# Biases of the experts by one product an element, and fewer pairs multiplied by VectorE

## Chip, cores and metric

The kernel runs on all 8 cores of one Trainium2 chip, each with 8 of the 64 batch elements. The metric is the device time of the slowest core, in microseconds (us): 405.87 us before, the median of three runs (404.49 to 406.4).

## What is computed

One transformer block: attention in which each query reads 5 interpolated places of the context for each head, and then a mixture of 8 experts of which each token uses the best 2.

```python
def attention(k, v, q, ...):              # k = v = ctx (120 rows), q = layernorm(x) (256 rows), 16 heads of 16
    K, V, Qp = k @ Wk.T + bk, v @ Wv.T + bv, q @ Wq.T + bq
    off = Qp @ Woff.T + boff                                  # 5 offsets a head and query
    loc_x = jnp.mod(ref + off + loc, sign_lens)
    ix = ((loc_x / (key_len - 1) * 2 - 1 + 1) * key_len - 1) / 2
    sk, sv = ...                                              # K and V interpolated at ix, 0.5 * (w0 * [i0] + w1 * [i0 + 1])
    attn = softmax(einsum('bhqd,bhqkd->bhqk', Qh / sqrt(HD), sk))
    return einsum('bhqk,bhqkd->bhqd', attn, sv) ... @ Wo.T + bo
def ffn(x, ...):
    weights = softmax(x @ W_router.T + b_router)              # all but the 2 largest set to zero
    expert_out = einsum('bsd,eod->bseo', x, W_experts) + b_experts
    return einsum('bseo,bse->bso', expert_out, weights)
x = x + attention(ctx, ctx, layernorm(x), ...)
x = x + ffn(layernorm(x), ...)
```

## The kernel before

Each core works through its 8 elements in a software pipeline: a table gives every stage of every element a moment, and each engine issues its stages in the order of these moments. The interpolation is a product with hat functions of the positions: VectorE makes some of them from PSUM (`bound`), ScalarE the others from rows fetched by DMA (`relu`, `cap`), and TensorE multiplies them by the keys and values (`gather`), 10 pairs an element into two PSUM banks in turn. A pair is read out either by VectorE, which multiplies it by the queries at once (`key_out`, the pairs in FUSED, 7 of 10), or by ScalarE as a copy (`gather_out`), which GpSimd then multiplies (`times_q`, the pairs in PLAIN, 3 of 10). A bank is free for the next pair but one when its pair is read out. The experts of an element are 8 jobs of TensorE, each with 128 tokens by two experts: one product adds the two biases (`pick` by `be_rows`), and six products follow. VectorE (6 jobs, `weigh_job`) or ScalarE (2 jobs) multiplies the results by the gates, and GpSimd adds the sums to the stream.

Of the kernel before, what the change touches and what calls it, by code (L numbers as in the profile page):

```python
# [62 lines left out]
FUSED = (0, 1, 3, 4, 6, 7, 9)  # L63
PLAIN = tuple(m for m in range(PAIRS) if m not in FUSED)
NF, NP = len(FUSED), len(PLAIN)
# [19 lines left out]
def constants():  # L85
# [39 lines left out]
    pick = np.zeros((BIAS_ROWS, NE // EJ, P), np.float32)  # L125
    for n in range(NE // EJ):
        pick[[n, 32 + n, 64 + n], n, :] = 1
# [14 lines left out]
def rows(dram, n):  # L142
# [6 lines left out]
    "norm_stats": -63, "norm": -72.75, "norm_apply": -64, "x_transpose": -58, "xn_t_out": -49.75, "xn_split": -52,  # L149
    "xn_upper": -45, "xn_lower": -64, "offsets": -43, "position_start": -42, "position_turns": -38.25,  # L150
    "position_modulo": -38.25, "position_below": -54, "position_wrap": -37.5, "position": -39, "position_hi": -35.75,
    "position_rest": -34.25, "position_mid": -35, "position_low": -31, "context": -40.25, "context_out": -40.75,
    "keys_values": (-37.25, -36), "differences": -33.5, "queries": (-34.75, -34.25), "queries_out": (-33.75, -31.75),
    "spread": (-27, -26, -24.5, -21, -15.25, -12, -8, -5), "bound": (-26.25, -25, -21, -18, -12, -9.75, -4.75, -3.25),
    "fetch": (-35, -33, -30, -28.25, -24, -22.75, -20.75, -20.5, -17.5, -17.25, -16.5, -14),
    "relu": (-30, -28.5, -24.5, -23, -21.25, -18.75, -18.25, -17.25, -12.5, -12.25, -11, -8.25),
    "cap": (-28.75, -22.75, -20, -19, -19, -18.25, -18, -16.75, -12.5, -10.25, -6.25, -3.75),
    "gather": (-24.75, -24, -18.75, -16.25, -16.25, -11.75, -11.75, -6.5, -5, -0.25), "gather_out": (-18, -8.75, -2.25),
    "times_q": (-4.25, 4.25, 5.5), "load": -40, "store_ix": -37.5, "positions": -29.5, "head_weights": 21.5,
    "load_stream": 34.25, "store": 112.25, "score": (2.75, 3.25, 3.75, 4.25), "soft_top": 4.25, "soft_less": 5.25,  # L160
    "exponentials": 5.5, "soft_total": 10.75, "soft_inverse": 11, "soft_weights": 13.25, "prob_hi": 15.5,
    "prob_rest": 19.25, "prob_mid": 17.25, "prob_low": 22,
    "weights": (25.5, 26.75, 29.25, 30.75, 33.75, 36.75, 39.5, 40, 41.5, 42),
    "times_v": (25.25, 27.5, 29, 30, 35.25, 37.25, 39.5, 40.75, 43.5, 44.25),
    "add_values": (28.5, 30.25, 32, 36.5, 39, 41.25, 44.75, 45.75), "fold": 51.5, "project": (48, 51.75),
    "residual": 44, "finish": 52, "moe_stats": 52.75, "moe_moments": 54.25, "moe_norm": 57.25, "moe_apply": 57.25,
    "moe_transpose": 61.25, "mx_t_out": 64.75, "mx_split": 63.25, "mx_upper": 82.5, "mx_lower": 64, "router": 81.25,
    "logits_add": 67, "logits_max": 69, "logits_less": 70, "moe_exponentials": 70.5, "moe_total": 70.75,
    "moe_inverse": 71.75, "moe_weights": 74.25, "best": 74.75, "chosen": 75, "others": 75.75, "gate": 76.25,
    "expert": (69, 72, 83, 83.75, 85.25, 85.5, 86.25, 91),  # L170
    "weigh_job": (78.5, 78.5, 82.25, 83.25, 86.5, 87.25, 88.75, 91.5), "add_parts": (83.75, 85), "add_experts": 85.5,
    "key_out": (-24.25, -21.25, -12.75, -11.25, -9, -1.75, 0.25),
# [4 lines left out]
        "setup_spread": (-50, -48.25, -45.75, -39.5, -39.5, -39.5, -37.5, -35.25, -30.75, -18.25), "load_first": -58.75,  # L177
        "load_router": -59.25, "load_experts": (-60, -57.75, -43, -38), "load_tables": -19, "setup_parts": -39.25,
        "setup_keep": -59.75, "setup_positions": -57.5, "setup_positions_out": -60, "setup_queries": -48.25,
        "setup_queries_hi": -46.25, "setup_differences": -52, "setup_biases": -51.25,  # L180
        "setup_experts": (-46.25, -39.75, -39, -14.25), "setup_experts_hi": (-42.5, -32.75, -24, -14),
        "setup_experts_lo": (-48.5, -43, -21.75, -17), "norm_stats": -58.25, "norm": -58, "norm_apply": -58,
        "x_transpose": -58.75, "xn_t_out": -60, "xn_split": -53.5, "xn_upper": -56.25, "xn_lower": -53.25,
        "offsets": -57.5, "position_start": -57, "position_turns": -54.25, "position_modulo": -54,
        "position_wrap": -53.25, "position": -47.75, "position_hi": -46.75, "position_rest": -51.5,
        "position_mid": -46.75, "position_low": -51.25, "context": -55.25, "context_out": -59.75,
        "keys_values": (-54.25, -51.75), "differences": -51.75, "queries": (-51, -45.25), "queries_out": (-42.5, -39),
        "spread": (-43.25, -37, -34.25, -30.25, -28.75, -26.5, -24.75, -21.75, -19.75, -17.75),
        "bound": (-42, -39.25, -36.5, -26.75, -26.25, -25.75, -23.5, -19, -18.25, -17),
        "fetch": (-54, -45.25, -42.25, -42.25, -39.75, -38.25, -34.25, -34.25, -30, -29.75),  # L190
        "relu": (-40.5, -36, -32.5, -30, -28.5, -24, -22.25, -19.5, -17.25, -17.25),
        "cap": (-35, -31.5, -31.5, -29.75, -25.75, -22, -20.75, -19, -17, -15.25),
        "gather": (-35.5, -34, -29, -27.5, -26, -24.75, -21.5, -19, -17.75, -13.25),
        "gather_out": (-25.75, -17.5, -14.5), "times_q": (-44, -27.5, -25.5), "store_ix": -58.75, "positions": -47.25,
        "head_weights": -5.5, "load_stream": -3.5, "store": 61, "score": (-11.75, -11.75, -11.75, -11.5),
        "soft_top": -9.75, "soft_less": -9.75, "exponentials": -10, "soft_total": -7.25, "soft_inverse": -6.75,
        "soft_weights": -5.5, "prob_hi": -7.75, "prob_rest": -5.25, "prob_mid": -6.75, "prob_low": -3.5,
        "weights": (-3, -0.5, 3.5, 5, 7.25, 8.75, 11, 15, 15.75, 17),
        "times_v": (-0.75, 2.25, 4.25, 5.5, 7.25, 11, 11.25, 14, 14.75, 16.5),
        "add_values": (-10, -5.5, 0, 3.5, 3.75, 5.5, 8.75, 17.75), "fold": 19, "project": (22.25, 22.5),  # L200
# [202 lines left out]
def program(nc, ins, out_d):  # L403
    (x, ctx, mask_t, wq_il, wq, woff, bq_il, bq_col, boff_col, wkv, bkv, wo, bo, wr, br, we, be, cons_d, setup_d, spread_d,
     weigh_d, pick_d) = ins
    with ExitStack() as es:
# [687 lines left out]
        def _(dve):  # L1094
# [364 lines left out]
            for s in MOMENTS:  # L1459
# [63 lines left out]
                for b, _ in due("gate", s):  # L1523
                    gates(b)
# [341 lines left out]
```

## Time and profile before

| | before |
|---|---|
| median of three runs | 405.87 us (404.49 to 406.4) |
| the profiled execution | 405.87 us |
| span of its slowest core | 404.3 us |
| TensorE (PE) busy | 347.4 us, 86% |
| VectorE (DVE) busy | 329.9 us, 82% |
| ScalarE (ACT) busy | 276.4 us, 68% |
| GpSimd (POOL) busy | 203.7 us, 50% |
| the chain that ended last | PE 54%, issue 15%, DVE 14%, ACT 6%, DMA 5%, POOL 3% |

The span goes from the first to the last instruction of the slowest core. Busy shares are averages over stages that have different limits. Products of TensorE overlap, so the duration of a record is longer than the time that one product adds to a row of them. The chain is followed back from the last instruction; "issue" in it is time in which the engine waited for nothing that the profile shows.

### The profile page before, as it was taken

Reading aid. Unit: us, or ns where it says so; the run is one execution under the profiler, and the core shown is the slowest. Engines: PE = TensorE matmul, PEld = TensorE weight load, DVE = VectorE, ACT = ScalarE, POOL = GpSimd, SP = SyncE. Lnnn points to the kernel's source line nnn. Section 1 sums busy time; section 2 is a strip of 40 time slices with the busy share of each in tenths; the row PEclk is TensorE's granted clock in tenths of the full one; section 3 lists DMA queues with packets and bytes.
Section 4 is the critical chain, followed back from the end, with each engine's and each line's share of the span. In section 5 each row is a group of like instructions: output and inputs, shape, how many; then the busy total and the mean of one; then the engine's idle time right before and its main releaser. Section 6 shows DMA issues by size and latency. Waiting matters only on the chain.

```text
span 404.3 us, 10290 instructions; the slowest of 8 cores (396.8 to 404.3 us)
## 1 busy us (share of the span) xinstructions
PE 347.4 (86%) x3054; PEld 222.0 (55%) x3054; DVE 329.9 (82%) x728; ACT 276.4 (68%) x384; POOL 203.7 (50%) x191
## 2 busy tenths in 40 slices
PE   2436978988888899999999999999989997989794
PEld 2215335544445566665566556656755664756563
DVE  2268889989899899899999969889988787898553
ACT  0117899999699879787969769988999961211110
POOL 2013066425735576295735825791477645648313
PEclk9985899999999999999999999999999998999979
DMA  5446869468556944648566656756666600110000
GB/s 166 137 147 156 320 203 310 155 231 233 185 156 184 240 183 120 212 137 223 167 163 238 199 150 215 221 138 223 196 203 221 205 12 2 38 28 27 1 28 27
DMA packets 29502, 64.69 MB, mean 160 GB/s; under 512 B 6918, under 2 KB 15910, under 8 KB 29448
## 3 DMA queue, kind: packets, MB, share of 16 engines
q1 hardware_dynamic: 28634, 64.01, 51.1%
q8 instruction: 26, 0.43, 0.4%
q14 instruction: 28, 0.23, 0.2%
q10 hardware_dynamic: 814, 0.02, 0.1%
HBM read 60.16 MB, written 2.49 MB: 155 GB/s over the span
## 4 chain that ended last, share of the span: by engine, by line
PE 54%; issue 15%; DVE 14%; ACT 6%; DMA 5%; POOL 3%; ACTq 1%; DVEq 1%; SPq 0%; POOLq 0%
PE expert_ps L1743 14%; PE gather_ps L1581 11%; PE spread_ps L1562 3%; DVE prod_v L1249 3%; PE misc L1636 3%; PE spread_ps L1743 3%; PE misc L1603 3%; PE misc L1679 3%; PE misc L1622 3%; PE expert_ps L1738 3%; PE misc L1695 2%; DMA clip_r<-units_ix 2%; DMA boff_sb<-in_boff_col 2%; DVE gathered L1195 2%; ACT clip_r L921 2%
## 5 line engine op out<-in xcount | busy, mean ns | idle before, releaser
L921 ACT ACTIVATE clip_r<-clip_r,cons 128x1024 f32<-128x1024 f32 x96 | 108.6, 1149 | 4.3 <-DMA clip_r<-units_ix 4.2
L927 ACT ACTIVATE clip_r<-clip_r 128x1024 f32<-128x1024 f32 x96 | 100.1, 1056 | 0.9
L847 POOL TENSOR_TENSOR sum_v<-sum_v,prod_v 128x512 f32<-128x512 f32 x56 | 73.1, 1315 | 32.2 <-DVE prod_v L1249 31.9
L1099 DVE TENSOR_SCALAR clip_d<-spread_ps 128x1024 f32<-128x1024 f32 x64 | 77.9, 1218 | 6.6 <-PE spread_ps L1562 6.4
L1581 PE MATMUL gather_ps<-clip_r,dkv 128*32 128x256 f32 x768 | 57.8, 390 | 5.2 <-ACT clip_r L927 3.7
L839 POOL TENSOR_TENSOR gathered<-gathered,q_x 128x512 f32<-128x512 f32 x24 | 30.8, 1288 | 55.5 <-ACT gathered L938 48.3
L1743 PE MATMUL expert_ps<-we_hi,mx_lo 128*128 128x512 f32 x104 | 52.1, 501 | 0.0
L1562 PE MATMUL spread_ps<-pos,spread 128*128 128x256 bf16 x256 | 39.8, 279 | 8.9 <-DVE clip_d L1099 8.4
L1249 DVE TENSOR_TENSOR prod_v<-misc,gathered 128x512 f32<-128x512 f32 x56 | 38.3, 683 | 7.6 <-PE misc L1603 6.8
L1743 PE MATMUL expert_ps<-we_hi,mx_hi 128*128 128x512 f32 x104 | 42.0, 404 | 0.0
L1743 PE MATMUL expert_ps<-we_lo,mx_hi 128*128 128x512 f32 x104 | 42.0, 404 | 0.0
L1195 DVE TENSOR_TENSOR gathered<-gather_ps,q_x 128x512 f32<-128x512 f32 x56 | 38.1, 680 | 4.1 <-PE gather_ps L1581 3.9
L1368 DVE SCALAR_TENSOR_TENSOR acc<-expert_ps,gate,acc 128x256 f32<-128x256 f32 x68 | 32.6, 481 | 10.4 <-PE expert_ps L1743 5.5
L1581 PE MATMUL gather_ps<-clip_d,dkv 128*32 128x256 f32 x512 | 40.4, 383 | 0.0
L1562 PEld LDWEIGHTS spread_ps<-pos,spread 128*128 128x128 bf16 x256 | 22.2, 100 | 27.8 <-issue 24.7
L1581 PEld LDWEIGHTS gather_ps<-clip_r,dkv 128*32 128x32 f32 x768 | 18.5, 108 | 28.5 <-issue 24.4
L1603 PE MATMUL misc<-pr_part,weigh 128*128 128x256 bf16 x140 | 27.3, 276 | 5.0 <-DVE prod_v L1249 4.0
L861 POOL TENSOR_TENSOR stream<-stream,part 128x512 f32<-128x512 f32 x16 | 20.8, 1302 | 17.1 <-ACT part L1033 16.2
L1581 PEld LDWEIGHTS gather_ps<-clip_d,dkv 128*32 128x32 f32 x512 | 17.7, 111 | 10.5 <-issue 0.8
L1603 PEld LDWEIGHTS misc<-pr_part,weigh 128*128 128x128 bf16 x140 | 9.3, 98 | 24.8 <-issue 24.1
L1743 PEld LDWEIGHTS expert_ps<-we_hi,mx_hi 128*128 128x128 f32 x104 | 20.1, 193 | 4.8
L1743 PEld LDWEIGHTS expert_ps<-we_hi,mx_lo 128*128 128x128 f32 x104 | 20.4, 196 | 3.8 <-issue 0.7
(148 smaller groups left out, 661.7 us busy)
## 6 DMA issues: line engine op xcount, KB each, us to landing
clip_r<-units_ix SPq DMA_DIRECT2D x96, 512.0 KB, 5.0
x_sb<-in_x SPq DMA_DIRECT2D x8, 256.0 KB, 5.8
gathered<-in_we SPq DMA_DIRECT2D x4, 512.0 KB, 9.0
stream<-in_x SPq DMA_DIRECT2D x8, 256.0 KB, 4.8
out<-stream SPq DMA_DIRECT2D x8, 256.0 KB, 3.3
ctx_sb<-in_ctx SPq DMA_DIRECT2D x8, 120.0 KB, 5.5
pr_part<-pr_parts SPq DMA_DIRECT2D x24, 40.0 KB, 1.9
wkv_sb<-in_wkv SPq DMA_DIRECT2D x1, 512.0 KB, 7.4
```

Source lines behind the costliest of these rows:

```text
L839: nc.gpsimd.tensor_tensor(both, both, keyed(b, m), ALU.mult).then_inc(prod_k_done, 1)
L847: nc.gpsimd.tensor_tensor(s, s, prod_v[:, (m - HP) % VB, :], ALU.add).then_inc(sum_v_done[m % HP], 1)
L921: nc.scalar.activation(clip_of(b, u), clip_of(b, u), ACT.Relu, bias=rowc(R_RAMP), scale=-1.0).then_inc(relu_done, 1)
L927: nc.scalar.activation(clip_of(b, u), clip_of(b, u), ACT.Relu, bias=1.0, scale=-1.0).then_inc(cap_done, 1)
L1099: nc.vector.tensor_scalar(clip_of(b, u), spread_ps[:, :], 0.0, 1.0, ALU.max, ALU.min).then_inc(bound_done, 1)
L1195: nc.vector.tensor_tensor(flat(gathered[b.par][:, 2 * m:2 * m + 2, :]), gather_ps[m % 2][:, :], flat(keyed(b, m)), ALU.mult).then_inc(keye ...
L1249: nc.vector.tensor_tensor(into, weights_ps(b, m), flat(gathered[b.par][:, 2 * m:2 * m + 2, :]), ALU.mult).then_inc(prod_v_done, 1)
L1368: nc.vector.scalar_tensor_tensor(acc[:, t, :], product, gate[:, t, e:e + 1], acc[:, t, :], ALU.mult, ALU.add).then_inc(expert_done, 1)
L1562: mm = nc.tensor.matmul(spread_ps[:, j * Q:(j + 1) * Q], spread[:, GH * ROW_UNITS.index(u) + j, :], pos[b.par][:, :], start=True, stop=True)
L1581: mm = nc.tensor.matmul(gather_ps[u // 2 % 2][32 * j:32 * j + 32, u % 2 * Q:(u % 2 + 1) * Q], dkv[b.par][:, 32 * h:32 * h + 32], clip_of(b ...
L1603: mm = nc.tensor.matmul(weights_ps(b, m)[:, u % 2 * Q:(u % 2 + 1) * Q], weigh[:, u % HG, :], pr_part[:, :, u // HG, :], start=True, stop=True)
L1743: mm = nc.tensor.matmul(job_ps(b, j), xs[:, d, t * P:(t + 1) * P], ws[:, d, EJ * c * OUT_D:EJ * (c + 1) * OUT_D], start=False, stop=(n == ...
```

## The change

It has three parts. The bias product of each job is gone (64 on a core). Instead, VectorE splits an element's gates into an upper and a lower part (`gate_split`), TensorE turns them (`gate_turn`), ScalarE copies them out (`gate_out`), one product of the turned gates by the biases gives the weighted biases of all 256 tokens (`gate_bias`), ScalarE copies it out (`bias_out`), and GpSimd adds it to the stream (`add_bias`). For elements 0 to 4 this uses the second expert bank, for elements 5 to 7 the first bank of the pairs. Second, VectorE multiplies 7, 7, 7, 6, 6, 5, 5, 5 of the ten pairs of elements 0 to 7, where it took 7 of each; ScalarE and GpSimd take the rest. Third, nearly every moment in the table of the order is another; the lines of the table are cut here to a few.

```diff
-FUSED = (0, 1, 3, 4, 6, 7, 9)
-PLAIN = tuple(m for m in range(PAIRS) if m not in FUSED)
+FUSED_SETS = {7: (0, 1, 3, 4, 6, 7, 9), 6: (0, 3, 4, 6, 7, 9), 5: (0, 3, 4, 7, 9)}
+FUSED = [FUSED_SETS[n] for n in (7, 7, 7, 6, 6, 5, 5, 5)]
+PLAIN = [tuple(m for m in range(PAIRS) if m not in fused) for fused in FUSED]
...
 # the default moments (elements 0, 1, 2, 4 to 7 have their own, also changed)
-    "expert": (69, 72, 83, 83.75, 85.25, 85.5, 86.25, 91),
+    "gate_split": 84.75, "gate_turn": 101, "gate_out": 100.5, "gate_bias": 101.75, "bias_out": 101.75,
+    "expert": (72.25, 73.25, 79.75, 81.25, 85, 85.5, 86.75, 94),
...
+        def bias_bank(b):
+            return expert_ps[1][:, :] if gathers(b) else gather_ps[0][:, :]
...
+            def add_bias(b):
+                pool.wait_ge(bias_done, b.n + 1)
+                pool.wait_ge(parts_added, EJ * (b.n + 1))
+                s = flat(stream[b.n % XB][:, :, :])
+                nc.gpsimd.tensor_tensor(s, s, flat(bias[:, :, :]), ALU.add).then_inc(bias_added, 1)
...
+            def gate_out(b):
+                act.wait_ge(turn_full, b.n + 1)
+                if b.has(1):
+                    act.wait_ge(bias_full, b.n)
+                nc.scalar.copy(gate_t[:, :], bias_bank(b)[0:BIAS_ROWS, 0:P]).then_inc(turn_done, 1)
+
+            def bias_out(b):
+                act.wait_ge(bias_full, b.n + 1)
+                if b.has(1):
+                    act.wait_ge(bias_added, b.n)
+                nc.scalar.copy(flat(bias[:, :, :]), bias_bank(b)).then_inc(bias_done, 1)
...
+            def gate_split(b):
+                dve.wait_ge(gate_done, b.n + 1)
...
+                both = flat(gate[:, :, :]).rearrange("p (c e) -> p c e", c=1)
+                nc.vector.tensor_scalar(gate_parts[:, 0:2, 0:QT * NE].bitcast(U32), both.broadcast_to([P, 2, QT * NE]).bitcast(U32),
+                                        UPPER, None, ALU.bitwise_and).then_inc(gate_split_done, 1)
+                dve.wait_ge(gate_split_done, 2 * b.n + 1)
+                nc.vector.tensor_tensor(gate_parts[:, 2:3, 0:QT * NE], both, gate_parts[:, 0:1, 0:QT * NE], ALU.subtract
+                                        ).then_inc(gate_split_done, 1)
...
+            def gate_turn(b):
+                pe.wait_ge(gate_split_done, 2 * (b.n + 1))
+                if gathers(b):
+                    job_out(pe, b, last_job(b, 1))
+                else:
+                    pair_out(pe, Batch(B - 1), PAIRS - 2)
+                    pe.wait_ge(bias_done, b.n)
+                nc.tensor.transpose(bias_bank(b)[0:BIAS_ROWS, 0:P], flat(gate_parts[:, :, :]), ident).then_inc(turn_full, 1)
+
+            def gate_bias(b):
+                pe.wait_ge(turn_done, b.n + 1)
...
+                nc.tensor.matmul(bias_bank(b), gate_t[:, :], be_rows[:, :], start=True, stop=True).then_inc(bias_full, 1)
...
             def expert(b, j):
+                if j == 1 and b.has(1):
+                    pe.wait_ge(bias_done, min(b.n, sum(gathers(Batch(n)) for n in range(B))))
...
-                nc.tensor.matmul(job_ps(b, j), pick[:, c, :], be_rows[:, :], start=True, stop=False)
                 n = 0
                 for d in range(DC):
                     for xs, ws in ((mx_lo, we_hi), (mx_hi, we_lo), (mx_hi, we_hi)):
                         n += 1
                         mm = nc.tensor.matmul(job_ps(b, j), xs[:, d, t * P:(t + 1) * P],
-                                              ws[:, d, EJ * c * OUT_D:EJ * (c + 1) * OUT_D], start=False, stop=(n == 3 * DC))
+                                              ws[:, d, EJ * c * OUT_D:EJ * (c + 1) * OUT_D], start=(n == 1), stop=(n == 3 * DC))
```

## Rows read from the trace of the kernel before

**Rows 1.** Windows, one stretch: engines' busy us (instructions), granted clock, DMA share, GB/s.

```profile
200.00:250.00 50.00, 48.97 (x450) 31.94 (x451) 44.45 (x104) 39.84 (x56) 27.68 (x26) 1.00 0.61 189
```

**Rows 2.** Chain that ended last, near the end: start us, us, engine, tile, line.

```profile
379.61 0.45 PE expert_ps L1706 x4
...
389.34 0.23 PE spread_ps L1738
389.58 1.41 PE spread_ps L1743 x6
```

**Rows 3.** Groups by line on DVE, POOL and ACT: busy us, mean ns, idle before.

```profile
L1195 DVE TENSOR_TENSOR gathered<-gather_ps,q_x 128x512 f32<-128x512 f32 x56 | 38.1, 680 | 4.1 <-PE gather_ps L1581 3.9
...
L1356 DVE TENSOR_TENSOR gate<-weight,others 128x16 f32<-128x16 f32 x8 | 1.9, 242 | 0.7 <-DVE others L1349 0.7
...
L839 POOL TENSOR_TENSOR gathered<-gathered,q_x 128x512 f32<-128x512 f32 x24 | 30.8, 1288 | 55.5 <-ACT gathered L938 48.3 <-DVE upper L1298 4.4 <-DVE prod_v L1249 2.8
...
L938 ACT COPY gathered<-gather_ps 128x512 f32<-128x512 f32 x24 | 13.9, 579 | 4.0 <-PE gather_ps L1581 2.3 <-DVE prod_v L1249 1.7
```

More of the change, by code:

```diff
@@ L124, in constants @@
                 weigh[32 * g + REP * j + rep, g, 32 * j + v:32 * j + v + HD] = 1
-    pick = np.zeros((BIAS_ROWS, NE // EJ, P), np.float32)
-    for n in range(NE // EJ):
-        pick[[n, 32 + n, 64 + n], n, :] = 1
+    pick = np.zeros((P, 2 * BIAS_ROWS), np.float32)
     tables = (t.reshape(t.shape[0], -1).view(np.uint32) >> 16 for t in (spread, weigh, pick))
@@ L165 @@
[L165 to L169, printed above, removed]
@@ new lines @@
+    "logits_add": 64.5, "logits_max": 64.75, "logits_less": 66.5, "moe_exponentials": 74.25, "moe_total": 70,
+    "moe_inverse": 72, "moe_weights": 73.25, "best": 74.5, "chosen": 74.5, "others": 75.5, "gate": 78,
+    "gate_split": 84.75, "gate_turn": 101, "gate_out": 100.5, "gate_bias": 101.75, "bias_out": 101.75,
+    "expert": (72.25, 73.25, 79.75, 81.25, 85, 85.5, 86.75, 94),
+    "weigh_job": (81.5, 83, 83.5, 84.5, 89.25, 90.75, 90.75, 97), "add_parts": (89, 89.5), "add_experts": 104,
+    "key_out": (-26, -19.25, -10.75, -7.5, -2.25, -1, 2.25), "add_bias": 103.25,
@@ new lines @@
+        "weights": (-0.25, 1.25, 3, 5.75, 8, 9, 12.5, 14, 15, 16.5),
+        "times_v": (0.75, 2, 3.75, 7, 7.5, 9.75, 12.5, 15.25, 16.25, 17.5),
+        "add_values": (-15.75, -8.75, -6.75, -3, -1.75, 3.5, 9.75, 10.75), "fold": 12.5, "project": (21.25, 21.25),
+        "residual": -1, "finish": 25.25, "moe_stats": 25.5, "moe_moments": 27, "moe_norm": 14.75, "moe_apply": 28.25,
+        "moe_transpose": 25.5, "mx_t_out": 24.25, "mx_split": 32.75, "mx_upper": 37, "mx_lower": 34.5, "router": 28.75,
@@ new lines @@
+        "logits_add": 32.5, "logits_max": 33.5, "logits_less": 34.25, "moe_exponentials": 33.25, "moe_total": 36.5,
+        "moe_inverse": 38, "moe_weights": 38, "best": 38.75, "chosen": 40.75, "others": 44, "gate": 44.5,
+        "gate_split": 48, "gate_turn": 63.25, "gate_out": 57.75, "gate_bias": 65.5, "bias_out": 65.5,
+        "expert": (38.5, 38.75, 39.5, 41, 43, 48.25, 53.25, 55.5),
+        "weigh_job": (46, 46.25, 41.25, 43.75, 50.75, 58.25, 59.5, 61.75), "add_parts": (53.75, 67), "add_experts": 80,
@@ new lines @@
+        "key_out": (-31.75, -26.5, -23.25, -21.75, -19.25, -17.5, -13.5), "add_bias": 78.75,
+    },
+    1: {
+        "norm_stats": -72.5, "norm": -69.75, "norm_apply": -70.75, "x_transpose": -67, "xn_t_out": -67.25,
+        "xn_split": -65.25, "xn_upper": -65.75, "xn_lower": -65.5, "offsets": -65.25, "position_start": -59.5,
+        "position_turns": -58.25, "position_modulo": -57.25, "position_below": -57.25, "position_wrap": -55.75,
+        "position": -55.75, "position_hi": -53.5, "position_rest": -49.75, "position_mid": -45, "position_low": -46,
+        "context": -69.75, "context_out": -68.75, "keys_values": (-61.75, -59.5), "differences": -47,
+        "queries": (-42.75, -40), "queries_out": (-38.25, -35.5),
+        "spread": (-36.25, -33, -26.75, -25.75, -23.25, -23.25, -21.75, -19, -18.5, -14.75),
+        "bound": (-35, -33.25, -29, -26.25, -23.5, -22.25, -21.25, -18.75, -17.25, -13.25),
+        "fetch": (-46.25, -43.25, -40.25, -37.5, -37.25, -35.75, -35, -32.5, -30.25, -19),
+        "relu": (-33.75, -30.25, -27.5, -26.75, -26.25, -25.25, -20, -19.5, -19, -18.5),
+        "cap": (-32.5, -29.75, -27, -26.75, -23, -20.75, -19.75, -19.5, -18.25, -16.25),
+        "gather": (-30.25, -28.5, -24.25, -23.5, -23.25, -20.5, -18.75, -17.5, -14.25, -11.5),
+        "gather_out": (-25.75, -19.0, -11.75), "times_q": (-35.75, -32.5, -27.5), "store_ix": -58.25,
+        "positions": -53.5, "head_weights": 8, "load_stream": 25.75, "store": 103.75,
+        "score": (-8.5, -6.75, -5.5, -5.5), "soft_top": -4.25, "soft_less": -4.25, "exponentials": -5.5,
+        "soft_total": -3, "soft_inverse": -1.25, "soft_weights": 2.25, "prob_hi": -1.25, "prob_rest": 2.75,
+        "prob_mid": 0.75, "prob_low": 5.25, "weights": (5, 6.75, 7.5, 9.5, 10.5, 11.75, 13.75, 16.25, 18.75, 19.5),
+        "times_v": (9.5, 10.5, 11.5, 11.75, 13.5, 15.5, 18, 19.75, 26, 28.5),
+        "add_values": (9.5, 15, 15, 18.5, 21.25, 21.75, 22, 27.5), "fold": 32.25, "project": (27.25, 27.75),
+        "residual": 33.75, "finish": 34, "moe_stats": 34.5, "moe_moments": 35.75, "moe_norm": 37.25, "moe_apply": 40,
+        "moe_transpose": 39, "mx_t_out": 32.5, "mx_split": 41.25, "mx_upper": 33.5, "mx_lower": 48.75, "router": 41.75,
+        "logits_add": 43, "logits_max": 43.5, "logits_less": 43.5, "moe_exponentials": 37, "moe_total": 44.25,
+        "moe_inverse": 47, "moe_weights": 48, "best": 48.25, "chosen": 49.5, "others": 49.75, "gate": 50.5,
+        "gate_split": 60.25, "gate_turn": 75.75, "gate_out": 71, "gate_bias": 78.75, "bias_out": 74.5,
+        "expert": (47.5, 49.25, 58, 59.5, 59.5, 62.25, 68.5, 70),
+        "weigh_job": (52, 56, 53, 59.75, 64.75, 68.5, 69, 71.75), "add_parts": (70.25, 72), "add_experts": 85.25,
+        "key_out": (-28.25, -26.5, -23.75, -21.75, -18.5, -14.0, -11.75), "add_bias": 77.75,
+    },
@@ new lines @@
+    2: {
+        "norm_stats": -87.75, "norm": -87.75, "norm_apply": -83, "xn_t_out": -53.75, "xn_split": -52.5,
+        "xn_upper": -47.5, "xn_lower": -62.25, "offsets": -48, "position_start": -49, "position_turns": -47.25,
+        "position_modulo": -46.25, "position_below": -44.75, "position_wrap": -44, "position": -45.5,
+        "position_rest": -42.5, "position_mid": -40, "position_low": -41.5, "context": -86.75, "context_out": -61.5,
+        "keys_values": (-44.25, -44), "differences": -43.25, "queries": (-42.25, -35), "queries_out": (-35, -34),
+        "spread": (-33.5, -31.25, -27.5, -25.5, -24.5, -20.25, -19, -18.25, -14.5),
+        "bound": (-32.75, -30.5, -28.5, -24.5, -23.75, -18.75, -17.5, -13.75, -10.5),
+        "fetch": (-38.75, -36, -35.5, -35.5, -28.75, -27.5, -25.5, -23.25, -21.25, -19.75, -17),
+        "relu": (-32.75, -31, -29.75, -27.25, -26.75, -24.5, -23.75, -22.5, -19, -18, -15.75),
+        "cap": (-31.75, -27.75, -27.75, -26.5, -25.75, -24.5, -21.75, -19.75, -17.25, -16.5, -15.75),
+        "gather": (-28.5, -26.25, -25.25, -24, -23, -18.75, -18, -17.5, -16.25, -12.75),
+        "gather_out": (-25.5, -20.0, -15.0), "times_q": (-19.5, -12.75, -6.5), "load": -96.5, "store_ix": -40.75,
+        "positions": -39, "head_weights": 12.5, "load_stream": 8.5, "store": 110.25,
+        "score": (-8.75, -8.75, -8.5, -6.75), "soft_top": -4.5, "soft_less": -2.5, "exponentials": -0.5,
+        "soft_total": 6, "soft_inverse": 6.25, "soft_weights": 8, "prob_hi": 2.5, "prob_rest": 9.25, "prob_mid": 3.25,
+        "prob_low": 11.75, "weights": (10.5, 15, 16, 20.25, 22.75, 26, 27, 27.75, 30, 35.5),
+        "times_v": (18.75, 19.25, 20.25, 22.25, 23.75, 24.5, 25, 27, 30.25, 34.25),
+        "add_values": (31.5, 35, 35.25, 36.5, 39.5, 41.25, 43, 43.25), "fold": 45.5, "project": (40.75, 41),
+        "residual": 24.5, "finish": 43, "moe_stats": 44, "moe_moments": 45.75, "moe_norm": 46.75, "moe_apply": 49.75,
+        "moe_transpose": 51, "mx_t_out": 45.5, "mx_split": 55, "mx_upper": 54.25, "mx_lower": 56.25, "router": 53,
+        "logits_add": 55.75, "logits_max": 56.5, "logits_less": 56.5, "moe_exponentials": 53.75, "moe_total": 58.25,
+        "moe_inverse": 58.75, "moe_weights": 59, "best": 61.5, "chosen": 62.25, "others": 63.25, "gate": 65.5,
+        "gate_split": 71.5, "gate_turn": 89.5, "gate_out": 94.75, "gate_bias": 90, "bias_out": 96,
+        "expert": (61.25, 63.5, 66.25, 67.75, 70, 71.5, 74, 80.5),
+        "weigh_job": (66.25, 68.5, 68.75, 69.5, 76, 77.5, 81, 83.25), "add_parts": (69.25, 76), "add_experts": 102,
+        "key_out": (-26.75, -24.0, -20.5, -18.25, -12.0, -11.25, -7.5), "add_bias": 99.75,
+    },
@@ new lines @@
+    3: {
+        "x_transpose": -53.5, "load": -99.75, "finish": 54.75, "moe_stats": 54.75, "moe_norm": 50, "moe_transpose": 61,
+        "key_out": (-26.0, -10.75, -7.5, -2.25, -1.0, 2.25), "gather_out": (-21.0, -20.75, -13.0, -8.5),
+        "times_q": (-18.0, -17.75, 4.25, 8.5),
+    },
+    4: {
+        "norm_stats": -51.75, "norm": -61.5, "norm_apply": -49, "x_transpose": -50.5, "xn_t_out": -50.75,
+        "xn_split": -28.25, "xn_upper": -30, "xn_lower": -14.75, "offsets": -44, "position_start": -39.75,
+        "position_turns": -36, "position_modulo": -32.75, "position_below": -32, "position_wrap": -31.5,
+        "position": -38.25, "position_hi": -36.75, "position_rest": -28, "position_mid": -34.75, "position_low": -25,
+        "context": -36.5, "context_out": -37.75, "keys_values": (-35.5, -33), "differences": -27.75,
+        "queries": (-23, -22), "queries_out": (-27.25, -27),
+        "spread": (-24, -18.5, -13.75, -8.5, -3.75, -0.25, 2.25, 5.5),
+        "bound": (-19.5, -17.25, -15.5, -8.75, -3.75, 1, 4.75, 6.75),
+        "fetch": (-26.25, -22.25, -22.25, -19.5, -19, -17, -13.75, -8, -6.25, -5.75, 0, 12),
+        "relu": (-28.5, -28.25, -26.75, -17, -17, -13, -12.5, -8.5, -8.25, 0, 1.75, 3.25),
+        "cap": (-28, -24.25, -23, -17, -10.5, -8.75, -5.5, -4.5, -1.25, 0.5, 2.75, 3.25),
+        "gather": (-20, -13.75, -11.25, -7, -5.5, 1.5, 2, 6.5, 10, 11.25), "gather_out": (-10.75, -10.75, 1.25, 4.75),
+        "times_q": (-0.25, 9.5, 12.75, 14.5), "load": -62.5, "store_ix": -30.5, "positions": -22.5,
+        "head_weights": 44.75, "load_stream": 49.25, "store": 130.5, "score": (14.25, 14.75, 16.5, 19.75),
+        "soft_top": 19, "soft_less": 19.25, "exponentials": 15.5, "soft_total": 22, "soft_inverse": 22.5,
+        "soft_weights": 27.75, "prob_hi": 22, "prob_rest": 28.5, "prob_mid": 24.75, "prob_low": 30.75,
+        "weights": (30.75, 31.75, 38.75, 40.75, 42, 46.75, 47.5, 49.25, 49.5, 51.25),
+        "times_v": (35.75, 39, 41.25, 41.75, 43.5, 44.75, 46.75, 48, 50, 52.25),
+        "add_values": (46.25, 47, 48, 48.25, 53, 53, 53.75, 60.75), "fold": 62.5, "project": (58.5, 60.75),
+        "residual": 40, "finish": 65, "moe_stats": 66.5, "moe_moments": 68.5, "moe_norm": 69.75, "moe_apply": 71.75,
+        "moe_transpose": 74.25, "mx_t_out": 71.75, "mx_split": 74.5, "mx_upper": 81, "mx_lower": 79, "router": 76.25,
+        "logits_add": 74.5, "logits_max": 74.5, "logits_less": 76.75, "moe_exponentials": 77.75, "moe_total": 77.75,
+        "moe_inverse": 78.5, "moe_weights": 78.75, "best": 81.25, "chosen": 81.25, "others": 81.5, "gate": 83,
+        "gate_split": 84, "gate_turn": 103.5, "gate_out": 101.25, "gate_bias": 105, "bias_out": 103,
+        "expert": (83.25, 85.75, 85.75, 90, 92, 95, 96, 97.25), "weigh_job": (88, 89.25, 86.5, 89, 90, 92, 93, 93.25),
+        "add_parts": (93, 95), "add_experts": 105.5, "key_out": (-17.25, -1.75, -1.0, 6.75, 9.0, 12.25),
+        "add_bias": 102.5,
+    },
@@ new lines @@
+    5: {
+        "norm_stats": -59.75, "norm": -51.25, "norm_apply": -46.75, "x_transpose": -38.25, "xn_t_out": -46.75,
+        "xn_split": -36.75, "xn_upper": -29.5, "xn_lower": -24.75, "offsets": -30, "position_start": -27.5,
+        "position_turns": -25, "position_modulo": -24, "position_below": -21.75, "position_wrap": -20.25,
+        "position": -20.5, "position_hi": -20.25, "position_rest": -17, "position_mid": -20.25, "position_low": -16,
+        "context": -21.5, "context_out": -22.5, "keys_values": (-17.5, -17), "differences": -13.5,
+        "queries": (-10.75, -10.5), "queries_out": (-15.25, -14), "spread": (-9, -6.75, -3.5, 0.25, 6.25, 8, 12.75),
+        "bound": (-8, -5.25, -3.25, 3.25, 9.25, 14.5, 20.25),
+        "fetch": (0.75, 9.75, 11.5, 16.25, 16.75, 17.5, 18.5, 18.75, 19.5, 20.5, 22, 22.5, 25),
+        "relu": (-16.5, -15.75, -12.75, -10.5, -10.25, -4.25, -3.5, 0.25, 6.75, 11, 13, 20.25, 22.5),
+        "cap": (-14.75, -13.75, -11.5, -8.75, -8.5, -3.5, -3.25, 5.25, 9.25, 13.5, 20.25, 21, 22.5),
+        "gather": (-5.75, -4.75, 0, 2.5, 5.5, 9, 11, 18, 18.5, 23.75), "gather_out": (-5.25, -4.0, 15.75, 20.5, 24.5),
+        "times_q": (-2.0, 21.75, 25.75, 25.75, 26.5), "load": -75.5, "store_ix": -5.75, "positions": 5.25,
+        "head_weights": 60, "load_stream": 57, "store": 134, "score": (27.75, 28, 28.25, 29.25), "soft_top": 29.5,
+        "soft_less": 29.75, "exponentials": 36.75, "soft_total": 35.25, "soft_inverse": 35.25, "soft_weights": 35.5,
+        "prob_hi": 40, "prob_rest": 42.5, "prob_mid": 42, "prob_low": 46.25,
+        "weights": (46, 50.5, 52.75, 54.75, 56, 56.5, 61, 61.25, 61.5, 64.75),
+        "times_v": (50.75, 51, 52, 52, 52.5, 55, 58.5, 59.75, 64.5, 68.5),
+        "add_values": (53.75, 58.75, 59, 62.75, 64.25, 66, 68.25, 68.5), "fold": 71, "project": (72.5, 74),
+        "residual": 65.25, "finish": 71.25, "moe_stats": 71.25, "moe_moments": 71.5, "moe_apply": 72.5,
+        "mx_t_out": 78.25, "mx_split": 74.25, "mx_upper": 83.25, "mx_lower": 79.5, "router": 79.75, "logits_add": 75.5,
+        "logits_max": 77.5, "logits_less": 81.75, "moe_exponentials": 82.25, "moe_total": 82.5, "moe_inverse": 82.5,
+        "moe_weights": 82.75, "best": 86.5, "chosen": 92.25, "others": 93.25, "gate": 93.5, "gate_split": 98,
+        "gate_turn": 94.75, "gate_out": 91.25, "gate_bias": 94.75, "bias_out": 108,
+        "expert": (88, 88.25, 89.25, 90, 93.5, 93.75, 94.25, 97.5),
+        "weigh_job": (95, 95.75, 85.5, 88, 97.25, 98.75, 100.5, 103.75), "add_parts": (92.25, 93.5), "add_experts": 106,
+        "key_out": (-4.75, 7.75, 14.0, 21.75, 24.0), "add_bias": 95.75,
+    },
@@ L430, in program @@
         weigh = sb("weigh", [P, HG, P], BF16)
-        pick = sb("pick", [BIAS_ROWS, NE // EJ, P], BF16)
+        gate_parts = sb("gate_parts", [P, 3, 32])
+        gate_t = sb("gate_t", [BIAS_ROWS, P], F32R)
+        bias = sb("bias", [P, QT, OUT_D])
         wq_hi = sb("wq_hi", [P, DC, HP * P], F32R)
@@ L598, in program @@
                         (cons[:, C_SCORE:C_ALL], cons_d[:, C_SCORE:C_ALL])]
-        moe_loads = [(flat(pick[:, :, :]), pick_d.bitcast(BF16)), (be_sb, be)]
+        moe_loads = [(flat(gate_parts[:, :, :]).bitcast(BF16), pick_d.bitcast(BF16))]
+        for first in (0, 32, 64):
+            for t in range(QT):
+                moe_loads.append((be_sb[first + NE * t:first + NE * (t + 1), t * OUT_D:(t + 1) * OUT_D],
+                                  bass.AP(be.tensor, 0, [[OUT_D, NE], [1, OUT_D]])))
         router_loads = [(flat(wr_sb[:, :, :]), wr), (flat(br_sb[:, :, :]), br)]
@@ L639, in job_out, with pairs_before @@
                 eng.wait_ge(expert_done, EJ * (nV * b.n + V_JOBS.index(j) + 1))
+        def pairs_before(sets, n):
+            return sum(len(pairs) for pairs in sets[:n])
         def pair_out(eng, b, m):
-            if m in FUSED:
-                eng.wait_ge(keyed_done, NF * b.n + FUSED.index(m) + 1)
+            if m in FUSED[b.n]:
+                eng.wait_ge(keyed_done, pairs_before(FUSED, b.n) + FUSED[b.n].index(m) + 1)
             else:
-                eng.wait_ge(gathered_done, NP * b.n + PLAIN.index(m) + 1)
+                eng.wait_ge(gathered_done, pairs_before(PLAIN, b.n) + PLAIN[b.n].index(m) + 1)
         def keyed(b, m):
@@ L881, in _ @@
                     times_q(b, n)
+                for b, _ in due("add_bias", s):
+                    add_bias(b)
                 for b, _ in due("add_experts", s):
@@ L1055, in _ @@
                     cap(b, RAMPED[b.n][n])
+                for b, _ in due("gate_out", s):
+                    gate_out(b)
+                for b, _ in due("bias_out", s):
+                    bias_out(b)
                 for _ in due("setup_positions_out", s):
@@ L1524, in _ @@
                     gates(b)
+                for b, _ in due("gate_split", s):
+                    gate_split(b)
                 for b, j in due("weigh_job", s):
@@ L1783, in _ @@
                     router(b)
+                for b, _ in due("gate_turn", s):
+                    gate_turn(b)
+                for b, _ in due("gate_bias", s):
+                    gate_bias(b)
                 for b, j in due("expert", s):
```

347 lines of the change are left out of this document (119 added, 228 removed).

## Prediction

> TensorE bounds the middle of this kernel: from 200 to 250 us it is busy for 48.97 of 50 us, while VectorE has 44.45, ScalarE 39.84 and GpSimd 27.68 [rows 1]. What leaves TensorE there is time gained, as long as VectorE, the next, follows.
>
> The change takes 64 bias products off TensorE. Their records are longer, but back to back one costs 0.23 us of the chain [rows 2], so 14.7 us go. An element gets in their place one transpose (four cost 0.45 us [rows 2], so about 0.1) and one product of 512 columns, at the price of one of the six in the job's 1.41 us [rows 2], about 0.25 with its start: 8 x 0.35 = 2.8 us. TensorE is relieved of about 12 us.
>
> Eight pairs leave VectorE at 0.68 us each, 5.4 us; two small gate operations an element, each near the 0.24 us of the gate's subtraction, give back 3.9 [rows 3]. VectorE gains only some 1.5 us. GpSimd gets 8 x 1.29 for the pairs and at least as much for adding the biases, ScalarE 8 x 0.58 for the pairs and sixteen small copies near that price [rows 3]: 21 and 14 us, on engines with room.
>
> So the 12 us won't all arrive. In the middle VectorE keeps 44.5 of 50 us, and its waits and TensorE's alternate; I expect about half, 6 us. The last element's eight experts run with TensorE alone on the chain, so 8 x 0.23 = 1.8 us less 0.35 is saved there, if the bias's own chain runs beside them. Almost every moment of the order of work also moves, which can cost or give a few us.
>
> The strongest way to the other side: in the last five elements a pair read out by ScalarE frees its bank only behind longer clip work, and GpSimd's product follows it; the eight moved pairs then cost 8 x (0.58 + 1.29 - 0.68) = 9.5 us [rows 3], the retimed order adds a few more, and the time is 409 us.
>
> Predicted: 399 us, between 392.5 and 406.5. Chances: faster 0.73, within half a per cent 0.12, slower 0.15.

## The result

The kernel after takes 395.72 us (median of four runs, 394.63 to 396.35) against 406.13 us before: a ratio of 0.9754, with a 95% interval of 0.9713 to 0.9794. The times were measured on several chips, so below a kernel's time stands beside that of the kernel before on the same chip, and stretches of their traces are compared. Some executions are in a slower state, with a lower granted clock on some cores; they count in the medians, but not in the ratios and not in the means over cores.

The page of the kernel after: first the busy time of each engine on its slowest core, then the chain that ended last.

```profile
PE 337.7 (86%) x3006; PEld 217.4 (55%) x3006; DVE 334.2 (85%) x735; ACT 285.0 (72%) x408; POOL 224.0 (57%) x207
...
PE 40%; DVE 21%; issue 20%; ACT 8%; DMA 4%; POOL 3%; ACTq 1%; DVEq 1%; POOLq 0%; SPq 0%
```

TensorE lost 9.7 us of busy time and GpSimd gained 20.3. VectorE, which was to be relieved of some 1.5 us, has 4.3 us more. On the chain TensorE fell from 54% to 40% and VectorE rose from 14% to 21%.

The window that answers to [rows 1] (engines' busy us, granted clock, DMA share, GB/s):

```profile
200.00:250.00 50.00, 46.35 (x453) 30.77 (x454) 46.12 (x97) 44.99 (x64) 35.97 (x31) 0.97 0.65 179
```

TensorE and VectorE are now level there, and GpSimd has 8.3 us more to do. The chain that answers to [rows 2], in the last element's eight jobs (start us, us, engine, tile, line):

```profile
382.71 1.41 PE expert_ps L1815 x6
384.12 0.11 PE gather_ps L1783
384.23 1.40 PE expert_ps L1815 x6
385.63 0.23 PE gather_ps L1789
385.87 2.82 PE spread_ps L1815 x12
```

Two jobs now follow each other in 2.82 us, with no bias product between; the one transpose (L1783) and the one product (L1789) cost 0.34 us together. The groups that answer to [rows 3], and the two new operations of VectorE (busy us, mean ns, idle before):

```profile
L1242 DVE TENSOR_TENSOR gathered<-gather_ps,q_x 128x512 f32<-128x512 f32 x48 | 32.6, 680 | 1.6 <-PE gather_ps L1638 1.4
...
L1416 DVE TENSOR_TENSOR gate_parts<-gate,gate_parts 128x16 f32<-128x16 f32 x8 | 2.3, 294 | 0.8
L1413 DVE TENSOR_SCALAR gate_parts<-gate 128x32 uint32<-128x32 uint32 x8 | 1.6, 203 | 0.0
...
L862 POOL TENSOR_TENSOR gathered<-gathered,q_x 128x512 f32<-128x512 f32 x32 | 42.7, 1341 | 31.6 <-ACT gathered L969 31.5
...
L969 ACT COPY gathered<-gather_ps 128x512 f32<-128x512 f32 x32 | 18.3, 578 | 1.4 <-PE gather_ps L1638 1.3
```

The eight pairs moved at nearly the forecast prices (0.68 us on VectorE, 1.34 on GpSimd, 0.58 on ScalarE). The next table says where in the execution the time went. It is worked out from the profiled execution of each kernel: on each core, the start of VectorE's row maximum of the scores of the first and of the last element, which cut the execution into three; each figure is the median of the eight cores (the cores of a kernel scatter by 1.5 to 3.3 us in the middle column, as a standard deviation). As each row is one execution, differences of 1 or 2 us between rows are within the scatter. Of the 64 jobs of the experts on a core, 40 begin between the first and the last scores and 24 behind the last, in the kernels before and after alike.

| us | to the first scores | first to last scores | last scores to the end | ratio to before (95%) |
|---|---|---|---|---|
| before | 71.2 | 266.6 | 63.7 | 1 |
| new order alone | 68.2 | 266.1 | 63.5 | 0.986 (0.979 to 0.992) |
| new order and pairs, biases as before | 68.0 | 260.9 | 64.3 | 0.974 (0.968 to 0.980) |
| new order and biases, pairs as before | 65.2 | 266.1 | 62.8 | 0.979 (0.974 to 0.984) |
| new biases alone, in the old order | 68.1 | 293.8 | 65.8 | 1.056 (1.050 to 1.062) |
| after | 65.2 | 262.6 | 61.7 | 0.975 (0.971 to 0.979) |
| before, bias products left out | 70.8 | 268.1 | 59.6 | 0.982 (0.976 to 0.989) |
| after, 64 useless products more | 65.9 | 264.9 | 63.8 | 0.980 (0.973 to 0.987) |
| after, 8 useless VectorE products more | 66.6 | 265.6 | 61.0 | 0.980 (0.973 to 0.987) |

### The profile page after: what moved, and what is told of

It is laid out like the page before. It is cut to its first block, busy times and chain, and to the rows that moved or that the text cites. A ratio compares the mean times of both kernels' runs of the same rounds, so it can differ in the third digit from the quotient of the medians.

```text
span 393.9 us, 10365 instructions; the slowest of 8 cores (386.3 to 393.9 us)
## 1 busy us (share of the span) xinstructions
PE 337.7 (86%) x3006; PEld 217.4 (55%) x3006; DVE 334.2 (85%) x735; ACT 285.0 (72%) x408; POOL 224.0 (57%) x207
## 4 chain that ended last, share of the span: by engine, by line
PE 40%; DVE 21%; issue 20%; ACT 8%; DMA 4%; POOL 3%; ACTq 1%; DVEq 1%; POOLq 0%; SPq 0%
PE expert_ps L1815 11%; PE gather_ps L1638 8%; DVE clip_d L1146 4%; DVE prod_v L1296 3%; PE misc L1679 3%; PE spread_ps L1619 3%; PE misc L1660 3%; ACT clip_r L958 3%; PE spread_ps L1815 2%; PE misc L1693 2%; ACT clip_r L952 2%; PE misc L1729 2%; DVE gathered L1242 2%; DMA pos<-ix_parts 1%; DMA boff_sb<-in_boff_col 1%
## 5 line engine op out<-in xcount | busy, mean ns | idle before, releaser
L1638 PE MATMUL gather_ps<-clip_r,dkv 128*32 128x256 f32 x768 | 59.1, 392 | 7.7 <-ACT clip_r L958 3.5
L862 POOL TENSOR_TENSOR gathered<-gathered,q_x 128x512 f32<-128x512 f32 x32 | 42.7, 1341 | 31.6 <-ACT gathered L969 31.5
L1815 PE MATMUL expert_ps<-we_hi,mx_lo 128*128 128x512 f32 x104 | 46.5, 447 | 2.6 <-DVE acc L1429 1.6
L1242 DVE TENSOR_TENSOR gathered<-gather_ps,q_x 128x512 f32<-128x512 f32 x48 | 32.6, 680 | 1.6 <-PE gather_ps L1638 1.4
```

What stands on the lines that cost most here:

```text
L862: nc.gpsimd.tensor_tensor(both, both, keyed(b, m), ALU.mult).then_inc(prod_k_done, 1)
L1242: nc.vector.tensor_tensor(flat(gathered[b.par][:, 2 * m:2 * m + 2, :]), gather_ps[m % 2][:, :], flat(keyed(b, m)), ALU.mult).then_inc(keye ...
L1638: mm = nc.tensor.matmul(gather_ps[u // 2 % 2][32 * j:32 * j + 32, u % 2 * Q:(u % 2 + 1) * Q], dkv[b.par][:, 32 * h:32 * h + 32], clip_of(b ...
L1815: mm = nc.tensor.matmul(job_ps(b, j), xs[:, d, t * P:(t + 1) * P], ws[:, d, EJ * c * OUT_D:EJ * (c + 1) * OUT_D], start=(n == 1), stop=(n ...
```

## The experiments

The first four take the change apart into its three parts: the order of the work, the biases and the pairs. In each the table of moments is that of one kernel, with the moments of a step that the other lacks put in or taken out.

**The new order alone.**

```diff
-PLAN, DIFFER = ...   # moments of before
+PLAN, DIFFER = ...   # moments of after, without the steps of the biases; a moved pair's
+                     # key_out at the moment of its gather_out
```

> The kernel before with only the moments of the kernel after: the 64 bias products stay in the jobs, VectorE takes 7 of ten pairs of every element. Theory A (the products that leave TensorE are the main gain): 403 to 407 us, about the time before, since TensorE's work is as before. Theory B (the new order is the main gain, above all in the first 70 us, where the first element's scores end 6 us earlier in the trace of after although no expert has run): 396 to 400 us, and the first scores as early as after.

Measured: 402.91 us against 408.42 us before, ratio 0.986. This is between the two theories: over half of the gain of after by the ratios, without any change of the work. The mean span of the cores says about half: 401.5 us before and 396.4 here, while the kernel after had 390.9 in its own runs. The first scores come 3 us earlier, the stretch between the first and the last scores is as before.

**After, with the biases put back.**

```diff
+                nc.tensor.matmul(job_ps(b, j), pick[:, c, :], be_rows[:, :], start=True, stop=False)
...
-            def gate_split(b): ...   # and gate_turn, gate_out, gate_bias, bias_out, add_bias
```

> The kernel after with the biases put back as they were: a product in each of the 64 jobs, no gate split, no turn, no separate addition; its pairs and its order stay. Theory A: at least 6 us of the 10 are lost, 402 us or more. Theory B: TensorE's extra 12 us are mostly absorbed, at most 4 us are lost, 396 to 399.5 us.

Measured: 398.26 us against 408.42 us, ratio 0.974. The 64 products are back on TensorE and the ratio is that of after, within the intervals. Theory A, that TensorE's relief is the main gain, falls here. The stretch between the scores is 260.9 us, no longer than after's 262.6; only the first scores are 2.8 us later.

**After, with the pairs put back.**

```diff
-FUSED = [FUSED_SETS[n] for n in (7, 7, 7, 6, 6, 5, 5, 5)]
+FUSED = [FUSED_SETS[n] for n in (7, 7, 7, 7, 7, 7, 7, 7)]
```

> The kernel after with VectorE multiplying 7 of ten pairs in every element again, a moved pair's readout at the moment that it has in the order after. Theories A and B: 8 pairs of 0.68 us come back to VectorE in elements 3 to 7, 5.4 us spread over 200 us, 0 to 4 us lost, 395.5 to 400 us. A third theory, C (the pairs are the main gain): 401 us or more.

Measured: 400.18 us against 408.42 us, ratio 0.979. The first scores are as early as after's (65.2 us), and the stretch between the scores is again 266.1 us. Both kernels with seven pairs in the new order have 266.1 us there, the two with the moved pairs 260.9 and 262.6. A ratio of 0.979 to the 406 us of the kernel before would be 397.6 us, in the range of theories A and B and below theory C's: the pairs are a part of the gain and not the main one.

**The new biases alone.**

```diff
 # before's moments; gate_split, gate_turn, gate_out, gate_bias, bias_out and add_bias of the kernel
 # after put in behind the gates and the last jobs of an element
+    "gate_split": 76.25, "gate_turn": 93.75, "gate_out": 95, "gate_bias": 94, "bias_out": 96.75, "add_bias": 97.25,
```

> The kernel before with only the new handling of the biases, its steps put into the old order where the trace of before shows their inputs ready; the pairs stay at 7 of ten. Theory A: 397 to 401 us. Theory B: 402 to 407 us, as the old order's first 70 us and its waits stay.

Measured: 432.16 us against 408.42 us, ratio 1.056; neither theory. The first scores came 3.1 us earlier than before, but 27 us were lost between them and the last. The waits (engine, line waited for: us in total, times, longest us) show that the six new steps, at the places where they were put by hand, hold up other work of the same engines:

```profile
POOL stream L1379 <- ACT bias L1566: 19.9, 6, 6.6
ACT dctx_t L1477 <- PE misc L2207: 17.1, 4, 5.6
...
DVE prod_v L1785 <- PE misc L2149: 14.5, 11, 5.2
```

VectorE's wait for the products by the head weights was 6.8 us before. The run says what a poor place for these steps costs, and nothing of what the best place in the old order would give.

**TensorE's time by itself.** Two runs take 64 products away or add as many and change nothing else. The first leaves the biases of the experts out of its result.

```diff
-                nc.tensor.matmul(job_ps(b, j), pick[:, c, :], be_rows[:, :], start=True, stop=False)
```

> The kernel before with the 64 bias products left out and nothing in their place, so that the experts' biases are missing from the output; order, pairs and all other work stay. Theory A' (TensorE limits the middle, and the new handling of the biases spends what it saves): 14.7 us of TensorE's chain go, the time falls by 8 us or more, ratio to the kernel before 0.98 or less, and the stretch from the first to the last element's scores is shorter by 5 us or more. Theory V (the middle is held by VectorE and by the waits between the engines, so that relief of TensorE alone is worth little there): that stretch stays within 2 us, the gain is at most the last 16 jobs' 16 x 0.23 = 3.7 us, ratio 0.99 to 1.0.

Measured: 404.45 us against 408.72 us, ratio 0.982 (0.976 to 0.989). The ratio lies between the theories. The stretches speak for theory V: from the first to the last scores 268.1 us, 1.5 us longer than before, though 40 of the products are gone there, and from the last scores to the end 59.6 us, 4.1 us shorter. The span averaged over the cores fell from 401.9 to 397.7 us on this chip, 4.2 us, as much as the last stretch lost. So the gain is behind the last scores; there 24 jobs lie and not 16, which makes 5.5 us of products where theory V counted 3.7.

The window of one core, before and then without the products:

```profile
200.00:250.00 50.00, 48.91 (x448) 31.74 (x446) 43.73 (x103) 42.10 (x59) 28.16 (x26) 1.00 0.60 193
```

```profile
200.00:250.00 50.00, 46.91 (x443) 30.34 (x446) 45.05 (x104) 40.77 (x57) 29.22 (x27) 1.00 0.69 190
```

TensorE is 2 us less busy in this window, and over the whole stretch the work does not come faster: the time turned into idle time of TensorE.

```diff
+                nc.tensor.matmul(job_ps(b, j), weigh[0:BIAS_ROWS, 0, :], flat(weigh[0:BIAS_ROWS, :, :]), start=True, stop=True)
                 n = 0
                 for d in range(DC):
```

> The kernel after with one useless product ahead of each job's six, of the shape of the former bias product (96 rows, 512 columns, bf16) and overwritten by them: TensorE has 64 products more, all else is as after. Theory A': 8 us or more slower than after, ratio to the kernel before 0.995 or more. Theory V: at most 4 us slower than after, most of it in the last 16 jobs, ratio 0.975 to 0.985, and the stretch from the first to the last element's scores longer by less than 2 us.

Measured: 400.99 us against 408.72 us, ratio 0.980, about half a per cent above after's. The stretch between the scores is 2.3 us longer than after's, 0.3 beyond what theory V allowed; 40 of the products lie there, 9.2 us at 0.23 us each (an estimate from the chain of the kernel before). The rest to the end is 2.1 us longer. Theory A', 8 us or more, falls.

**VectorE's time by itself.**

```diff
                 for b, n in due("key_out", s):
                     key_out(b, n)
+                for b, n in due("gather_out", s):
+                    if PLAIN[b.n][n] in (1, 6):
+                        nc.vector.tensor_tensor(idle[:, :], cons[:, 0:512], cons[:, 0:512], ALU.mult)
```

> The kernel after with one useless VectorE product of 128 by 512 elements at each place where a moved pair is read out, eight in elements 3 to 7; it waits for nothing and nothing waits for it, and the pairs stay with ScalarE and GpSimd. Theory V1 (moving the pairs helped because it took 5.4 us off VectorE, which holds the middle): the stretch from the first to the last element's scores grows from 262.6 us to 266 to 268 us, as with the pairs put back, and the ratio to the kernel before is 0.985 to 0.99. Theory V2 (it helped through the banks and GpSimd, VectorE's time itself is absorbed in its idle time): the stretch stays within 1.5 us of 262.6 us, the ratio at 0.973 to 0.979.

Measured: 400.44 us against 407.94 us, ratio 0.980; the stretch is 265.6 us, 3.0 us longer than after's. The line's durations are least, median and longest in ns:

```profile
L1520 DVE TENSOR_TENSOR idle<-cons x8: 667/682/1770, 131.3 to 329.1; 128x512 bf16<-128x512 f32 x8
```

Most of them took 0.68 us, but on every core some took 1.07 to 1.84, so the eight add 6.6 to 7.8 us to VectorE and not 5.4. Of these 3.0 us appear in the stretch: more than theory V2 allows and less than V1 asks. The ratio, 0.980 (0.973 to 0.987), is not told apart from after's 0.975. So VectorE's time can be a part of the 4 to 5 us that the pairs are worth there; how much of them it is, and how much the other path of the pairs, stays open.

## Why the time was forecast nearly right and the reason was not

The prediction said 399 us, the kernel takes 395.72 us. The step that failed was the first: that TensorE bounds the middle because it is busy for 48.97 of 50 us, so that what leaves it is time gained. On it rested 6 of the 7.45 us that the forecast's terms add up to (the sum itself gives 398.4). The runs give that relief little or nothing in the middle, taken here as the stretch from the first to the last scores (the start of VectorE's row maximum of the scores of the first and of the last element), and the order of the work and the moved pairs, to which the forecast gave no gain, brought most of the 10 us. That the total came near is luck.

- **The main cause is the new order of the work.** The kernel before with nothing changed but the moments of the order took 402.9 us against 408.4 us, a ratio of 0.986 (0.979 to 0.992), more than half of the whole 2.5%. The mean span of the cores fell by 5.1 us, about half of the whole. The prediction named the order and gave it no term: "a few us" either way. Three us of it lie ahead of the first scores (71.2 us to 68.2 us), and 2.6 of them are there already when VectorE begins the last part of the positions (27.7 to 25.1 us, medians of the cores). TensorE's granted clock from 25 to 70 us was higher too, 0.96 to 1.00 against 0.81 to 0.96 before, but from that part of the positions to the first scores it took 43.1 us against 43.5, so the clock is not what gave the lead. Where the other 2 or 3 us lie, the stretches of the one profiled execution don't show; it was one of this kernel's longer ones, 404.3 us.
- **The second cause is the eight pairs that left VectorE.** With the new order and the moved pairs, and the biases handled as before, the kernel took 398.3 us, 4.6 us less than with the order alone; its stretch from the first to the last scores was 260.9 us instead of 266.1. The prediction counted 5.4 us of VectorE here, set them against new costs on VectorE and gave the rest no gain of its own, as if only TensorE's time counted. Whether the gain is VectorE's time or the other path of the pairs is not settled: eight useless VectorE products, added to the kernel after, took 6.6 to 7.8 us and lengthened the stretch by 3.0 us, and the ratios of the two kernels, 0.980 and 0.975, have overlapping intervals.
- **Relief of TensorE was worth little or nothing in the middle.** The kernel before with its 64 bias products left out and nothing in their place went from the first to the last scores in 268.1 us, against 266.6 us with them, though 40 of the products lie there, 9.2 us at the 0.23 us of the chain. The forecast of 6 us from this term is what fell. Of the time behind the last scores, where the other 24 lie, 4.1 us went, and the span averaged over the cores fell by 4.2 us in all. The other direction agrees: with 64 useless products added to the kernel after, the stretch between the scores grew by 2.3 us. As these are single traces, and the slowest core's ratio without the products was 0.982, a gain of 1 or 2 us in the middle is not excluded.
- **What the new handling of the biases does give lies mostly at the start.** In the new order it brings the first scores from 68.2 to 65.2 us, and put alone into the old order it brought them from 71.2 to 68.1. No expert has run by then. Most of the lead comes from the setup: the rounding of the biases stands on VectorE ahead of the last part of the positions of the first element. The rows of VectorE on one core (start us, us, engine, line) are those of before, then those of the kernel in the new order with the biases put back, then those of after:

```profile
24.78 0.42 DVE L1432 CAST be_rows<-gathered 96x512 bf16<-96x512 f32 x1
...
27.12 0.74 DVE L1440 SCALAR_TENSOR_TENSOR be_rows<-be_rows,cons,gathered 32x512 bf16<-32x512 bf16 x1
28.04 0.48 DVE L1174 SCALAR_TENSOR_TENSOR ix_parts<-ix_parts,cons,rest 80x256 bf16<-80x256 bf16 x1 [0.17 <-DVE be_rows L1440]
```

```profile
20.55 0.41 DVE L1890 CAST be_rows<-gathered 96x512 bf16<-96x512 f32 x1
...
23.30 0.74 DVE L1898 SCALAR_TENSOR_TENSOR be_rows<-be_rows,cons,gathered 32x512 bf16<-32x512 bf16 x1
24.21 0.48 DVE L1627 SCALAR_TENSOR_TENSOR rest<-ix_parts,cons,below 80x256 f32<-80x256 bf16 x1 [0.17 <-DVE be_rows L1898]
26.88 0.47 DVE L1632 SCALAR_TENSOR_TENSOR ix_parts<-ix_parts,cons,rest 80x256 bf16<-80x256 bf16 x1
```

```profile
18.47 0.41 DVE L1491 TENSOR_SCALAR gathered<-gathered 96x512 uint32<-96x512 uint32 x1
...
19.52 0.68 DVE L1495 TENSOR_TENSOR be_rows<-gathered 32x512 fp32r<-32x512 f32 x1
20.37 0.48 DVE L1216 SCALAR_TENSOR_TENSOR rest<-ix_parts,cons,below 80x256 f32<-80x256 bf16 x1 [0.17 <-DVE be_rows L1495]
23.04 0.48 DVE L1221 SCALAR_TENSOR_TENSOR ix_parts<-ix_parts,cons,rest 80x256 bf16<-80x256 bf16 x1
```

- From the first rounding to the operation on the positions it is 3.66 us (20.55 to 24.21) in the old manner and 1.90 us (18.47 to 20.37) in the new, because three operations do what took five: 1.8 us less, on every core alike. The last part of the positions (`ix_parts`) begins at 28.04, 26.88 and 23.04 us on this core; as medians of the cores it is 27.7 us before, 25.2 with the biases put back and 22.9 after, and the first scores follow at 71.2, 68.0 and 65.2 us. So the shorter rounding shows 1.8 of the 2.8 us from 68.0 to 65.2; of the rest 0.6 us lie ahead of the rounding, where the cores scatter by more than that (on this core 2.1 us), and no cause is shown for them. The prediction did not look at the setup at all.
- **The biases' net gain is small.** On top of the new order with seven pairs they bring 402.9 to 400.2 us, ratios 0.986 and 0.979 with intervals that overlap. On top of order and moved pairs the ratios are 0.974 without and 0.975 with them, which the intervals don't tell apart either; the mean span of the cores is some 2 us shorter with them in both cases.
- **VectorE did not gain its 1.5 us.** Minus 5.4 us for the pairs and plus 3.9 for the gates were forecast and measured, and still its busy time rose from 329.9 to 334.2 us. The forecast had no term for VectorE waiting beside GpSimd: one short operation alone went from 2.6 to 6.1 us a core (last section). GpSimd's 21 us came as 20.3. ScalarE's 14 came as 8.6 on the slowest cores; its eight copies of the turned gates took 0.26 us each, and not the 0.58 of a pair's copy.
- **The end came near its price.** For the last element's jobs 1.8 us less 0.35 was forecast; from its gates to the end it took 16.1 us before and 14.1 after, medians of the cores, and the transpose and the product cost 0.34 us on the chain. That the bias's own chain runs beside the jobs held too. The 2.0 us are not the products alone, as the price of 0.23 us holds for the full clock: on the slowest core of before, TensorE was busy for 1.03 of the 3.19 us from 380.06, then the granted clock was 0.51, near the lower of its two levels (1.2 and 2.4 GHz), from 383.25 to 389.30, and the first two of the eight jobs ran so (start us, us, engine, tile, line):

```profile
383.25 0.58 PE expert_ps L1738
383.84 2.56 PE expert_ps L1743 x6
386.40 0.45 PE expert_ps L1738
386.85 2.50 PE expert_ps L1743 x6
```

- The next six jobs took 0.23 and about 1.4 us. Two jobs were that slow on six of the eight cores of before; after, on six cores one or two jobs were slow for at least a part.
- **The way to a slower time did not come.** The moved pairs were to wait for ScalarE's clip work and cost 9.5 us; with them the stretch between the scores became 4 to 5 us shorter.

How the misreading could have been seen: the busy time of TensorE joins the records of products that overlap, and a record of 0.39 us (the bias product) stood for 0.23 us of the chain. The Trainium skill, "Perfetto Trace Analysis", section "Identifying the Most-Contended Engine", says that the busy share of matrix products is not a good measure of how near the limit TensorE is, as they are pipelined, and that the share of the weight loads or the floating-point work is to be read in its place. The trace agrees: the weight loads had 31.94 of the 50 us where the products had 48.97 and VectorE 44.45, and with the bias products left out the stretch between the first and the last scores did not become shorter.

## What to carry to other kernels

A busy share of 98% of TensorE is no proof that it is the limit: leave work out of it, or add some that nobody waits for, and see whether the stretch moves; here 9 us less of TensorE did not shorten it and 9 us more lengthened it by 2.3 us. Read the added operations in the trace too: eight VectorE products meant as 5.4 us took 6.6 to 7.8. When a change brings its own order of the work, run that order on the old work first, as it can be the larger part of the gain. Compare how far the kernels are at an early point that the change's purpose can't have reached; a lead there belongs to the setup or the order.

## What the runs showed of the hardware that was not expected

VectorE's short operation that turns the positions into whole turns takes at most 0.35 us in the trace of before, but for one of 64 that took 0.85. After, four of its eight runs on a core were longer, up to 1.46 us (on one core three). On one core, three of the eight (start us, us, engine, line):

```profile
69.02 0.34 DVE L1190 TENSOR_SCALAR turns_i<-z,lens 80x256 int32<-80x256 f32 x1
101.81 0.34 DVE L1190 TENSOR_SCALAR turns_i<-z,lens 80x256 int32<-80x256 f32 x1
...
132.22 1.45 DVE L1190 TENSOR_SCALAR turns_i<-z,lens 80x256 int32<-80x256 f32 x1
```

GpSimd's rows on the same core, around those times:

```profile
99.68 1.28 POOL L870 TENSOR_TENSOR sum_v<-sum_v,prod_v 128x512 f32<-128x512 f32 x1 [0.79 <-DVE prod_v L1296]
102.10 1.27 POOL L870 TENSOR_TENSOR sum_v<-sum_v,prod_v 128x512 f32<-128x512 f32 x1 [1.14 <-DVE prod_v L1296]
...
132.22 1.30 POOL L862 TENSOR_TENSOR gathered<-gathered,q_x 128x512 f32<-128x512 f32 x1 [1.57 <-ACT gathered L969]
```

At 101.81 us GpSimd was between two operations, and the record took 0.34 us. At 132.22 us both began together, and VectorE's record ended at 133.67, just behind GpSimd's at 133.52. On another core VectorE began the same operation 0.01 us ahead of GpSimd; it took 0.34 us, and GpSimd's took 1.51:

```profile
133.00 0.34 DVE L1190 TENSOR_SCALAR turns_i<-z,lens 80x256 int32<-80x256 f32 x1
```

```profile
133.01 1.51 POOL L862 TENSOR_TENSOR gathered<-gathered,q_x 128x512 f32<-128x512 f32 x1 [1.57 <-ACT gathered L969]
```

Over the first core this one operation went from 2.5 to 6.2 us. As a mean of the cores it was 2.6 us before, 3.2 with the new order alone, 4.9 with the moved pairs besides and 6.1 after, where GpSimd adds the biases too. So work given to GpSimd isn't free for VectorE, and the order of the work sets which operations meet. The Trainium skill, "SBUF — State Buffer", section "SBUF: two separate sides", says that the two engines share a pair of ports, and that of a GpSimd operation and a VectorE operation that uses the pair the one that starts first holds it for the whole instruction while the other is blocked; the trace agrees for this operation, 1.45 us beside a GpSimd operation of 1.30 us and 0.34 us without one.
